# Attention layers of a graph network: logits, softmax and weighted sums in one walk over the edges

**Trace summary.** How to read it: one execution, slowest core, us unless ns; L and a number is a source line. 1 busy time by engine, 2 the same in 40 slices (tenths; PEclk the granted TensorE clock), 3 DMA queues, 4 the chain that set the end, 5 groups by cost and what they waited for, 6 DMA issues and landing times. The chain is left out here.

```text
span 9784.7 us, 183231 instructions
## 1 busy us (share of the span) xinstructions
PE 7267.9 (74%) x30867; PEld 5487.5 (56%) x30868; DVE 6309.0 (64%) x11370; ACT 907.5 (9%) x3742; POOL 4750.2 (49%) x5670
## 2 busy tenths in 40 slices
PE   1899969899997777756666639866663986666388
PEld 1899969788884334313444427644442774444266
DVE  1333356688865777701777867667786776778777
ACT  0222211100010000001000002200000220000012
POOL 0777610477644888800777710077771006777200
PEclk9999999899988999965888869788896987889698
DMA  9444445455531333384777756367775636777564
GB/s 43 112 120 121 118 138 188 118 156 153 152 107 59 108 108 108 114 318 176 185 189 191 195 135 171 104 180 188 192 197 138 168 113 169 189 190 197 140 167 122
DMA packets 1717751, 1476.66 MB, mean 151 GB/s; under 512 B 951333, under 2 KB 1311774, under 8 KB 1717140
## 3 DMA queue, kind: packets, MB, share of 16 engines
q1 hardware_dynamic: 1427508, 891.54, 35.0%
q0 software_dynamic: 163424, 409.43, 16.6%
q10 hardware_dynamic: 126720, 174.54, 4.9%
HBM read 1110.02 MB, written 364.81 MB: 151 GB/s over the span
## 5 line engine op out<-in xcount | busy, mean ns | idle before, releaser
L620 POOL DMA_INDIRECT gx<-table_g,gi x2352 | 2227.6, 947 | 799.2 <-issue 642.7
L859 PE MATMUL ps<-rows,oh 128*128 x5280 | 1728.4, 467 | 1070.5 <-POOLq L597 651.9
L859 PEld LDWEIGHTS ps<-rows,oh 128*128 128x128 f32 x5280 | 1113.2, 227 | 1657.1 <-POOLq L597 855.0
L1196 PE MATMUL ps<-work,oh 128*128 128x273 f32 (+1 forms) x7040 | 1662.8, 405 | 296.5 <-DVE work L1150 251.1
L1196 PEld LDWEIGHTS ps<-work,oh 128*128 128x128 f32 x7040 | 1360.4, 228 | 597.8 <-issue 220.7
L593 POOL COPY gi<-src_i 128x16 int32 (+1 forms) x250 | 51.2, 205 | 2322.5 <-ACTq L694 1669.5
L1150 DVE TENSOR_TENSOR work<-rows,xl 128x1024 f32<-128x1024 f32 (+1 forms) x880 | 872.7, 992 | 473.0 <-PE ps L1196 272.8
L736 DVE TENSOR_TENSOR work<-gx,ps 128x768 f32<-128x768 f32 x660 | 629.9, 954 | 688.5 <-PE ps L861 610.5
L1657 POOL TENSOR_SCALAR oh<-gx,lin 128x196 f32<-128x196 f32 x1176 | 906.2, 785 | 81.7 <-POOL lin L1653 81.2
L1382 PE MATMUL ps<-work,oh 128*128 128x272 f32 x3520 | 861.9, 398 | 45.5 <-issue 32.8
L620 POOL DMA_INDIRECT gx<-table_r,gi x784 | 742.5, 947 | 309.6 <-issue 195.6
(11 more groups left out here) (291 smaller groups left out, 7800.1 us busy)
## 6 DMA issues: line engine op xcount, KB each, us to landing
oh<-hot_d SPq DMA_DIRECT2D x880, 256.0 KB, 2.7
oh<-hotT_d SPq DMA_DIRECT2D x660, 256.0 KB, 3.0
dense_d<-big SPq DMA_DIRECT2D x588, 98.0 KB
dense_d<-big ACTq DMA_DIRECT2D x588, 98.0 KB, 1.8
hotT_d<-ohT SPq DMA_DIRECT2D x220, 256.0 KB
hot_d<-oh ACTq DMA_DIRECT2D x220, 256.0 KB, 2.0
ohT<-hotT_d SPq DMA_DIRECT2D x220, 256.0 KB
xs_g<-gx SPq DMA_DIRECT2D x660, 64.0 KB
```

The source lines that it names most:

```text
L620: pool.indirect_dma_start(m.gx[:, u, k, 0:w], None, table, bass.IndirectOffsetOnAxis(m.gi[:, odd, u * K + k:u * K + k + 1].bitcast(U32), 0 ...
L859: ins = nc.tensor.matmul(to, turned, rows, start=True, stop=not adds)
L1196: ins = nc.tensor.matmul(sums(u), m.oh[:, u, k, :], rhs(u % 2)[:, k, :], start=(k == 0), stop=(k == K - 1))
```

**Starting point.**

| what | value |
|---|---|
| time, median of 3 runs | 9762.08 us (9754.84 to 9772.41) |
| span of the profiled execution (no other time of it is given) | 9784.7 us |
| busy: TensorE, VectorE, GpSimd, ScalarE | 74%, 64%, 49%, 9% of the span |
| mean granted TensorE clock | 0.888 |

**Reference program.**

```python
def gatv2_layer(x, Wl, bl, Wr, br, att, bias, src, dst, n):
    xl = (x @ Wl + bl).reshape(n, H, C)
    xr = (x @ Wr + br).reshape(n, H, C)
    e = jax.nn.leaky_relu(xl[src] + xr[dst], NEG_SLOPE)
    logits = jnp.einsum('ehc,hc->eh', e, att)
    m = jax.ops.segment_max(logits, dst, num_segments=n)
    m = jnp.where(jnp.isfinite(m), m, 0.0)
    p = jnp.exp(logits - jax.lax.stop_gradient(m)[dst])
    denom = jax.ops.segment_sum(p, dst, num_segments=n)
    alpha = p / (denom[dst] + 1e-16)
    out = jax.ops.segment_sum(xl[src] * alpha[:, :, None], dst, num_segments=n)
    return out.mean(axis=1) + bias
...
h1 = gatv2_layer(x, Wl[0], bl[0], Wr[0], br[0], att[0], conv_bias[0], src, dst, n)
x = batchnorm_train(jax.nn.leaky_relu(h1, 0.01) + x, bn_gamma[0], bn_beta[0])
...
```

**Change tried.**

`attention_walk` takes the place of the three stages. It makes one pass of 55 turns of four visits plus ten turns more: in turn t the engines compute the logits of turn t and the weighted sums of turn t - 10. The softmax is taken for each of seven parts of at most eight turns, between two turns; a target that lies in two parts gets its two partial sums joined by their maxima. The features stay in SBUF, copied by ScalarE, which also copies the linear term of the logits beside the products as a 33rd element of each sum; probabilities and maxima of a part go through DRAM. TensorE still adds the gathered rows of one chunk in four, now with that matmul behind the four others. A second call of `runs` makes the flags again, cut at the parts. Buffers are laid over one another to make room.

```diff
+TURNS = G // RING
+SPAN = 8
+PARTS = [(b, min(b + SPAN, TURNS)) for b in range(0, TURNS, SPAN)]
+LAG = SPAN + 2
+XTURNS = 11
+NEAR = 1
...
+            nc.vector.tensor_scalar(m.att3[:, :, :], m.att3[:, :, :], 1.0 - LEAK, None, ALU.mult)
...
+    runs(nc, m, "all", [(0, TURNS)], True)
...
+def runs(nc, m, tag, spans, first_time):
...
+            for t, d in ((f1, m.first_d), (f2, m.last_d))[:n_out]:
+                for cols, flags in per_run(d):
+                    sp.dma_start(flags, t[:, cols]).then_inc(s("out"), 16)
+            sp.wait_ge(s("out"), 16 * n_out * len(spans))
+            for t, d in ((m.first_t, m.first_d), (m.last_t, m.last_d))[:n_out]:
                 sp.dma_start(t[:, :, :], d.rearrange("(g p k) -> p g k", p=P, k=K)).then_inc(s("in"), 16)
-            sp.wait_ge(s("in"), 32)
+            sp.wait_ge(s("in"), 16 * n_out)
...
+            for b, _ in spans:
+                nc.vector.memset(f1[0:1, 16 * b:16 * b + 1], 1.0).then_inc(s("begins"), 1)
...
+def attention_walk(nc, m, name, layer):
...
+    alone = sorted({0, 1, LAG, LAG + 1, TURNS - 1, TURNS, after - 1} | set(closes) | {e + 1 for e in closes}
+                   | {b + LAG for b in opens})
+    edges = sorted(set(alone) | {t + 1 for t in alone} | set(range(0, after, XTURNS))
+                   | {t + LAG for t in range(0, TURNS, XTURNS)})
+
+    def stretches(eng, body, special=None):
+
+
+        for lo, hi in zip(edges, edges[1:]):
+            if hi > after:
+                break
+            q = part_of(lo - LAG) if lo >= LAG else 0
+
+            def turn(i):
+                for u in range(RING):
+                    if lo in alone and special is not None:
+                        special(lo, u)
+                    body(i, u, lo, q)
+            if hi == lo + 1:
+                turn(lo)
+            else:
+                with eng.Fori(lo, hi, 1) as i:
+                    turn(i)
...
+            gather(nc, m, s, pool, m.table_d[name], w, (s("read"), s("kept")))
...
+            def reduce(i, u):
+
+                g = i * RING + u
+                dve.wait_ge(s("products"), g + 1)
+                dve.wait_ge(s("lin"), g + 1)
+                need(dve, s(f"stored{u}"), 16 * i)
+                nc.vector.tensor_reduce(m.lg[:, u, :], prod(u % 2).rearrange("p k h c -> p (k h) c"), AX.X, ALU.add
+                                        ).then_inc(s("logits"), 1)
+
+            def products(i, u):
+
+                g = i * RING + u
+                half = u % 2
+                if not u:
+                    here[:] = groups_of(nc, m, mybir.EngineType.DVE, i)
+                rows = rows_at(m, here[u])
+                tiles = prod(half)[:, :, :, 0:D]
+                z = m.psA[:, half, :].rearrange("p (k h c) -> p k h c", k=K, h=heads)
+                x = rows[:, :, 0:cols].rearrange("p k (h c) -> p k h c", h=heads)
+                att = att_row.rearrange("p (h c) -> p h c", h=heads).unsqueeze(1)
+                att_near = m.att3[:, layer, :].rearrange("p (h c) -> p h c", h=heads).unsqueeze(1)
+                dve.wait_ge(s("landed"), here[u] + 1)
+                dve.wait_ge(s("projected"), g + 1)
+                need(dve, s("logits"), g - 1)
+                nc.vector.tensor_tensor(tiles[:, 0:far], x[:, 0:far], z[:, 0:far], ALU.add).then_inc(s("summed"), 1)
+                nc.vector.scalar_tensor_tensor(out=tiles[:, far:K], in0=z[:, far:K], scalar=0.0,
+                                               in1=att_near.to_broadcast([P, NEAR, heads, D]), op0=ALU.max,
+                                               op1=ALU.mult).then_inc(s("read"), 1)
+                dve.wait_ge(s("summed"), g + 1)
+                nc.vector.scalar_tensor_tensor(out=tiles[:, 0:far], in0=tiles[:, 0:far], scalar=0.0,
+                                               in1=att.to_broadcast([P, far, heads, D]), op0=ALU.max,
+                                               op1=ALU.mult).then_inc(s("products"), 1)
+
+            def weigh(i, u, q, wrap):
+                g = i * RING + u
+                shape = [P, K, heads, D]
+                dve.wait_ge(s("weights"), 32 * (q + 1))
+                dve.wait_ge(s("kept"), g + 1)
+                need(dve, s("added"), g - 1)
+                p = weights(m.w_part, q, g - RING * opens[q]).unsqueeze(3).to_broadcast(shape)
+                x = kept_x(i - wrap, u).unsqueeze(2).to_broadcast(shape)
+                nc.vector.tensor_tensor(rhs(u % 2)[:, :, 0:cols].rearrange("p k (h c) -> p k h c", h=heads), p, x,
+                                        ALU.mult).then_inc(s("rhs"), 1)
+
+            def collect(i, u):
+                g = i * RING + u
+                blk = block_of(m, dve, g)
+                dve.wait_ge(s("added"), g + 1)
+                dve.wait_ge(s("acc"), g + 1)
+                to = acc[:, bass.ds(blk, 1), :].rearrange("p a w -> p (a w)")
+                nc.vector.tensor_tensor(to, to, sums(u % 2), ALU.add).then_inc(s("acc"), 1)
+
+            def join(q):
...
+            def hold(q):
+
+                own = acc[:, bass.ds(block_of(m, dve, RING * opens[q]), 1), :].rearrange("p a w -> p (a w)")
+                step(nc.vector.tensor_copy(m.held, own))
+                step(nc.vector.tensor_copy(own, m.zeros))
+
+            def softmax(q):
+
+                b, e = PARTS[q]
+                run = 16 * (e - b)
+                L, F = m.L_part[:, 0:run * heads], m.F_part[:, 0:run * heads]
+                by_head = [t.rearrange("p (f h) -> p h f", h=heads) for t in (L, F)]
+                new, end = m.new_seg[:, 16 * b:16 * e], m.end_seg[:, 16 * b:16 * e]
+                tail, flag, carry = (m.c8[:, n, 0:heads] for n in range(3))
+                tail_r, flag_r, out_r, carry_r = (m.r8[0:heads, n, :] for n in range(4))
+                dve.wait_ge(s("loaded"), 16 * (q + 1))
...
+                    for h in range(heads):
+                        ins = nc.vector.tensor_tensor_scan(by_head[1][:, h, way], cuts[:, way], source[:, h, way],
+                                                           -BIG, ALU.add, ALU.max)
+                    step(ins)
...
+            def special(t, u):
+                if u:
+                    return
+                if t - 1 in closes:
+                    softmax(closes.index(t - 1))
+                if t - LAG in opens[1:]:
+                    q = opens.index(t - LAG)
+                    collect(t - LAG - 1, RING - 1)
+                    dve.wait_ge(s("acc"), RING * opens[q] + 1)
+                    if q > 1:
+                        join(q - 1)
+                    hold(q)
+
+            def body(i, u, lo, q):
+                si = i - LAG
+                if lo < TURNS:
+                    products(i, u)
+                if lo >= LAG:
+                    weigh(si, u, q, (lo - LAG) // XTURNS * XTURNS)
+                if lo < TURNS:
+                    if u:
+                        reduce(i, u - 1)
+                    elif lo:
+                        reduce(i - 1, RING - 1)
+                elif lo == TURNS and not u:
+                    reduce(TURNS - 1, RING - 1)
+                if lo >= LAG:
+                    if u:
+                        collect(si, u - 1)
+                    elif lo > LAG and lo - LAG not in opens:
+                        collect(si - 1, RING - 1)
...
+            def keep(i, u, lo):
+                g = i * RING + u
+                if not u:
+                    here[:] = groups_of(nc, m, mybir.EngineType.Activation, i)
+                rows = rows_at(m, here[u])
+                act.wait_ge(s("landed"), here[u] + 1)
+                need(act, s("logits"), g - 1)
+                nc.scalar.copy(prod(u % 2)[:, :, :, D], rows[:, :, cols:cols + heads]).then_inc(s("lin"), 1)
+                if lo >= XTURNS:
+                    act.wait_ge(s("rhs"), g - XTURNS * RING + 1)
+                nc.scalar.copy(kept_x(i - lo // XTURNS * XTURNS, u), rows[:, :, cols + heads:w]).then_inc(s("kept"), 1)
+
+            def extra(i, u, q):
+                g = i * RING + u
+                local = g - RING * opens[q]
+                act.wait_ge(s("weights"), 32 * (q + 1))
+                need(act, s("added"), g - 1)
+                r = rhs(u % 2)
+                nc.scalar.copy(r[:, :, cols:cols + heads], weights(m.w_part, q, local)).then_inc(s("extra"), 1)
+                nc.scalar.copy(r[:, :, cols + heads:cols + 2 * heads], weights(m.m_part, q, local)).then_inc(s("extra"), 1)
+                nc.scalar.copy(r[:, :, acc_w - 1:acc_w],
+                               m.first_t[:, bass.ds(g, 1), :].rearrange("p a k -> p k a")).then_inc(s("extra"), 1)
+
+            def special(t, u):
+                if t in closes and u == 2:
+                    q = closes.index(t)
+                    if q:
+                        act.wait_ge(s("out"), 32 * q)
+                    for n in range(RING):
+                        act.wait_ge(s(f"stored{n}"), 16 * t)
```

(318 more changed lines are left out.)

17 lines of the change are left out of this document (7 added, 10 removed).

**Estimate beforehand.** VectorE was to bound the walk's middle; a layer's terms sum to 1450 us, 155 saved, 465 in three layers. 9762 - 465 + 75 for flags is about 9370; predicted 9375 us, range 9180 to 9640.

**Outcome.** The kernel now needs 5.5% less time.

The walk takes 9220.1 us (median of 4 runs, 9209.96 to 9246.58) beside 9761.59 us before: a ratio of 0.9445 (95% interval 0.9426 to 0.9464), 541.5 us less. The profiled execution spans 9217.6 us.

The account below looks back on a forecast made before the run.

Parts of the forecast that it names:

- a new bound on VectorE: Middle of each layer's walk: VectorE's 5.2 us a visit exceeds the 4.65 us that gathers need on average.
- the price of a visit: VectorE, middle of the walk: six durations added to 5.2 us a visit, 936 us for 180 visits per layer.
- the waits at the ends of the parts with the joins: Each layer: two tables of 512 KB barely fit into the turn left for them; with joins, 100 us.
- the second making of the flags, cut at the parts: Second flag stage with its small loads: gives back some 75 us of the saving.
- The lead: Start of each layer's walk: 40 visits at 4.65 us, 186 us, without its softmax part.
- The tail: End of each layer's walk: 40 visits at 2.2 us on TensorE and its one-hot loads, 88 us, without its softmax part.
- the five softmax parts of the middle: Softmax within each layer's walk: some 20 us a part, 140 us for all seven of a layer.
- The feared way to slower: Interleaved halves of a visit wait 0.9 us for each other and register work: adds about 490 us, near 9860; slower 0.14.

**Why the prediction was right, and which terms were off.**

**The main cause.** In each attention layer of the kernel before, VectorE waited for TensorE in the logits stage (204 us of the first layer), and TensorE there mainly for gathers (215 us) and for one-hot matrices (105 us); in the sums VectorE waited for TensorE and the features (134 us). The walk does the sums of earlier edges in the gaps beside the gathers of later ones. VectorE's busy time of a layer stays at about 1200 us (1211 before, 1195 after), and the layer shrinks from 1601 to 1395 us. The run that shows it: the walk with the sums held back until all logits were done, with the same work and bytes and only the one-hot matrices in other buffers, took 9987 us instead of 9220, even over the 9762 before. So the overlap is worth more than the whole gain: it also pays for what the walk costs, seven softmax parts of 20 us with joins of 5 to 13 us in place of one softmax stage of 112 us. What the walk saves in work alone (the features' way through DRAM, two small VectorE operations a visit) made the old kernel 0.95% faster, against 5.55% for the whole change.

**The forecast of a new bound on VectorE was right.** TensorE adds the gathered rows of one chunk in four. With TensorE adding none of them, VectorE had more work and TensorE less, and the kernel took 9291 us instead of 9220; with TensorE adding two, it took 9158 us. In stretches of the walk without a part's end VectorE is 97 to 99% busy.

**The forecast of 9375 us was 155 us too high, within its range of 9180 to 9640 but near the lower end.** Three terms of its sum were too large. The largest error is the price of a visit (one group of 512 edges with one block of targets), put at 5.2 us by adding up the six durations on VectorE. It took 4.76 us, because five of the six steps from one start to the next are some 0.08 us shorter than the instruction; over 180 visits and three layers that is about 240 us. The trace of the kernel before showed it too, had starts been read and not durations: where its addition for three chunks lasts 0.96 us, the next instruction starts after 0.87. The Vector Engine (DVE) Microarchitecture Reference of the Trainium skill, in its section on measured stream behaviour on trn2, gives 1.0417 ns a column and about 75 ns an instruction after queue overlap (that section's numbers are of 32-bit whole numbers unless it says otherwise; these instructions are float32). By this page of the Trainium skill a visit of 4145 columns in six instructions is estimated at 4.77 us, and the trace agrees with its 4.76.

The second is the waits at the ends of the parts with the joins, put at 100 us a layer. In the middle of the first layer they took about 75 us, what is left of 1036 without 180 visits and five softmax parts of 21 us each with their gaps; 48 of them are the five joins. The tables were there in time: no wait of VectorE for them shows there. The loads were issued 21 to 30 us before VectorE used the tables. The closest case was the first of the five: ScalarE waited 7.4 us for the table of maxima, until 5084.2, and VectorE used its table of probabilities at 5088.4.

The third is the second making of the flags, cut at the parts, put at 75 us; it took 37, from its first load at 4561.2 to the next stage at 4598.5:

```profile
4561.18 9.82 SPq L486 DMA_DIRECT2D big<-key_d  x21
...
4598.46 2.76 POOL L552 MEMSET spare<- 1x3200 f32 x1 [467.72 <-POOLq L2465]
```

**Two terms erred the other way.** The lead (40 visits of logits alone) took 223 us where 206 were put for it with its softmax part. The price was the average of 4.65 us a visit over all 220; the same 40 visits had taken 205 us in the kernel before, 5.1 us each. The tail (40 visits of sums alone) took 136 us where 108 were put with its softmax part. It holds a join too, and VectorE waited there 38 us for TensorE's sums. Why TensorE was behind isn't shown. The two buffers for the one-hot matrices, in place of four, are at most a part of it: matmuls waited 7.6 us for these matrices and weight loads 12.2.

The three large terms come to some 350 us. Lead and tail gave back about 135 and the five softmax parts of the middle some 20, and each layer's span behind the walk is about 7 us longer. That leaves some 25 us more than the 155: the two profiled executions lie 567 us apart, the medians 541.5. The part ahead of the flag stage, which wasn't looked into, is 16 us shorter in the one after.

**The feared way to slower did not come.** The two halves of a visit, interleaved in order, were to wait for each other and for register work by 0.9 us a visit. In the middle of the first layer VectorE waited for TensorE's projected rows for 31 us in 180 visits, 0.17 us each, and with its waits for TensorE's sums and those for nothing that the profile shows 51 us, 0.28 each.

**What to carry to other kernels.**

Where stages with different limits follow one another, add up the busy time of the engine that all of them use: 1211 us of VectorE in 1601 us of a layer showed how much a merged walk could win at most, 390 us, of which 206 came; the extra softmax parts and joins were the price of getting there. Price a stream of instructions on a full engine by the distance of their starts, not by their durations. Look for the bound again after such a merge: 54 us less of VectorE work shortened the old gather stage by 26 us only, while in the walk about a quarter of a microsecond more or less of it per visit moved the whole kernel by 60 to 70 us.

**What the runs showed of the hardware.**

Some gathers last up to twice as long when VectorE reads both inputs of an instruction from SBUF beside them. The gathers of the first layer, after (min/median/max ns):

```profile
L665 POOL DMA_INDIRECT gx<-table_g,gi x784: 940/946/2006, 4663.1 to 5917.0; - x196
```

and in the walk with the sums held back:

```profile
L665 POOL DMA_INDIRECT gx<-table_g,gi x784: 940/946/1202, 4655.6 to 5748.6; - x196
```

Of the walk's 784 gathers in that layer 147 took over 1.1 us, and 140 of these began while VectorE ran the weighting (the product of probabilities and features), the one instruction of a visit that reads both inputs from SBUF. In the timeline, weighting and gather of two visits:

```profile
5559.01 1.22 DVE L1371 TENSOR_TENSOR work<-spare,big 128x1024 f32 x1
5559.11 1.93 POOL L665 DMA_INDIRECT gx<-table_g,gi  x1 [0.30 <-issue]
...
5563.76 1.22 DVE L1371 TENSOR_TENSOR work<-spare,big 128x1024 f32 x1
5563.94 1.85 POOL L665 DMA_INDIRECT gx<-table_g,gi  x1 [0.30 <-issue]
```

Both gathers end 0.81 us after the weighting does (5561.04 after 5560.23, 5565.79 after 5564.98), and so do all of the 140, within 0.81 to 0.85 us, whenever they began. Gathers that began before a weighting or within its first 0.04 us kept their 0.94 to 0.97 us, and those that began in its last 0.26 us took 1.07 us at most. Of the 140, a gather that began early in a weighting and one that began late thus end at the same distance behind it: most of a gather's work comes after the weighting is over. The other seven of the 147 began beside the scans of a softmax part, as did the eight of over 1.1 us in the walk with the sums held back.

The Trainium skill's page SBUF — State Buffer, section on the two separate sides, says that GpSimd and VectorE share a pair of ports which the one that starts first holds for its whole instruction, VectorE also where it has two SBUF inputs and GpSimd reads SBUF. The trace agrees for a weighting that came first. It doesn't for a gather that came first: 48 weightings began during one and took their usual 1.21 to 1.24 us. In the logits stage before, where the large products read one input from PSUM, no gather of the first layer took over 1.06 us.

It should have cost little here, since VectorE and not GpSimd set the pace. What the walk would take without it wasn't tried.
